# Moving two attention levels' copies from VectorE to ScalarE, another way to the decay powers, and a separate interleaving for each slot

## The diff under test

Levels of attention a are taken in the order 32, 64, 4, 8, 16. The first two (PLAIN) are copied by ACT in three instructions without a mask, the other three by DVE with one as before. The powers of w come from two ramps (a scan of ones and its reverse) and two exponentials on ACT, in place of doublings on DVE. The low parts of the weights of attention b and the scaling of wbo go from POOL to DVE, and from the slot "first" to the slot "a1_f0" of the first pass. The low part of w1 is made in two halves. The order of attention a's steps is another, every slot of both passes has a string of its own, and the strings of the slots that were there before are others.

```diff
-LEVELS = range(2, 7)
+LEVELS = (5, 6, 2, 3, 4)
+PLAIN = 2
...
-STEPS_A = ["a_mix", "a_proj", "a_norm", "a_scale", "a_qkT", "a_kst", "a_ks", "a_klev0", "a_prod0", "a_q0", "a_klev1", "a_prod1",
-           "a_z0", "a_u", "a_q1", "a_lev0", "a_zero", "a_state", "a_qp2", "a_prod2", "a_cp0", "a_r0", "a_qp3", "a_klev2",
-           "a_cp1", "a_klev3", "a_klev4", "a_lag0", "a_z1", "a_qp4", "a_prod3", "a_lev2", "a_cp2", "a_qst", "a_r1", "a_lag1",
-           "a_ylag1", "a_cp3", "a_r2", "a_lag2", "a_lev4", "a_den", "a_ylag2", "a_ylag3", "a_cp4", "a_rden", "a_gr", "a_y",
+STEPS_A = ["a_mix", "a_proj", "a_norm", "a_scale", "a_qkT", "a_kst", "a_klev0", "a_q0", "a_q1", "a_zero", "a_klev1", "a_ks",
+           "a_prod0", "a_lev0", "a_qp2", "a_u", "a_prod1", "a_state", "a_cp0", "a_klev2", "a_prod2", "a_klev3", "a_qp3", "a_prod3",
+           "a_z0", "a_r0", "a_qp4", "a_cp1", "a_lag0", "a_z1", "a_lev2", "a_cp2", "a_r1", "a_lag1", "a_qst", "a_r2",
+           "a_cp3", "a_lag2", "a_klev4", "a_ylag1", "a_ylag2", "a_lev4", "a_cp4", "a_den", "a_rden", "a_y", "a_ylag3", "a_gr",
...
-STEPS_S = ["s_set", "s_w0", "s_pow", "s_mask", "s_w1", "s_lo0", "s_lm", "s_w2", "s_lo2", "s_split", "s_end"]
-
-
-PHASES = {"first": ((STEPS_M, 0), (STEPS_A, 0), (STEPS_S, 0), (STEPS_M, 1)), "a1_f0": ((STEPS_A, 1), (STEPS_F, 0), (STEPS_N, 0)),
+STEPS_S = ["s_mask", "s_set", "s_w0", "s_pow", "s_lo0", "s_lm", "s_w1", "s_lo2", "s_lo1", "s_end"]
+STEPS_W = ["s_w2", "s_w3", "s_lo3", "s_lo4", "s_lo5"]
+
+
+PHASES = {"first": ((STEPS_M, 0), (STEPS_A, 0), (STEPS_S, 0), (STEPS_M, 1)), "a1_f0": ((STEPS_A, 1), (STEPS_F, 0), (STEPS_N, 0), (STEPS_W, 0)),
           "b0_f1": ((STEPS_B, 0), (STEPS_F, 1), (STEPS_N, 1)), "b1_g0": ((STEPS_B, 1), (STEPS_F, 0), (STEPS_M, 0)),
           "a0_g1": ((STEPS_A, 0), (STEPS_F, 1), (STEPS_M, 1)), "g1": ((STEPS_F, 1),)}
+PHASES.update({"a3_f2": ((STEPS_A, 1), (STEPS_F, 0), (STEPS_N, 0)), "b2_f3": PHASES["b0_f1"], "b3_g2": PHASES["b1_g0"][:2]})
+SLOTS = (("a1_f0", "b0_f1", "b1_g0", "a0_g1"), ("a3_f2", "b2_f3", "b3_g2", "g1"))
 TURNS = {
-    "first": "2000122211112111231111111112111111111111132111111321121111121111111",
-    "a1_f0": "0101001011100010110000101110011001110100001111011011100001010100000100002000000200020",
-    "b0_f1": "0000101000000100111101100111010001010001000011100001010000110110110100000000011100000001000200000020"
+    "first": "220001321111132122111122211111121111113111111111111111111111111111",
+    "a1_f0": "010100100000011111000011111001003001001001000101000001011110111000000111100103000200233320",
+    "b0_f1": "1001000001000010011111010110001010000010000110010001000001010110000000010100100100001011100100020020"
              "0002000",
-    "b1_g0": "0000100010000101100110101101000100001100001100001010000110111010100001000001101001002001000000000000"
-             "0100202",
-    "a0_g1": "0011001010111000001010210111010001110000010110011000100010100011001000000100110001202",
+    "b1_g0": "0001000100001001111001100111100021010100110100010110000000000101011000010000101110000000010020000000"
+             "0002000",
+    "a0_g1": "0001010000010001111010011010000100100001110001100000100011010011011211000100001010122",
+    "a3_f2": "1010001111111000001110011111111111000000000011110011001000010000001000000200000200020",
+    "b2_f3": "0100010000100010110110110110010100010001001001110000101000100111001100000000011100000000100020000002"
+             "0002000",
+    "b3_g2": "0010010000100010110011010110011001100001000011100001010000101010111000010000011100000000100000000000"
+             "0000",
 }
...
-                slot(ORDER["a1_f0"], False)
-                slot(ORDER["b0_f1"], False)
-                slot(ORDER["b1_g0"], True)
-                if it < B // 2 - 1:
-                    slot(ORDER["a0_g1"], True)
-                else:
-                    slot(ORDER["g1"], True)
+                for name in SLOTS[it]:
+                    slot(ORDER[name], "g" in name)
...
+            def s_pow():
+
+                act.wait_ge(S("ramps"), 1)
+                act.activation(wpow[:, :], down[:, :], ACT.Exp, scale=decay[:, 0:1]).then_inc(S("powers"), 1)
+                act.activation(wrev[:, :], up[:, :], ACT.Exp, scale=decay[:, 0:1]).then_inc(S("powers"), 1)
 
             def s_w(i):
 
                 if i == 0:
                     act.wait_ge(S("w1_in"), 16)
-                    act.activation(w1h[:, :, :], w1in, ACT.Copy).then_inc(S("w_hi"), 1)
-                elif i == 1:
-                    act.wait_ge(S("wb_in"), WB_IN)
-                    act.activation(wbvh[:, :], wbvin, ACT.Copy).then_inc(S("w_hi"), 1)
+                    act.activation(w1h[:, :, :], w1in, ACT.Copy).then_inc(S("w1_hi"), 1)
+                    return
+                act.wait_ge(S("wb_in"), WB_IN)
+                if i == 1:
+                    act.activation(gwhs, gw[:, :].unsqueeze(1).broadcast_to([P, 4, E]), ACT.Copy).then_inc(S("gw_hi"), 1)
+                elif i == 2:
+                    act.activation(wbvh[:, :], wbvin, ACT.Copy).then_inc(S("wbv_hi"), 1)
                 else:
-                    act.activation(gwhs, gw[:, :].unsqueeze(1).broadcast_to([P, 4, E]), ACT.Copy).then_inc(S("w_hi"), 1)
 
                     dst = wqkh[:, :, :].rearrange("p g (h u f) -> p (g h) u f", u=2, f=FB)
                     src = wqkin.rearrange("p a (h f) -> p (a h) f", f=FB)
                     for u in range(2):
-                        act.activation(dst[:, :, u, :], src, ACT.Copy).then_inc(S("w_hi"), 1)
+                        act.activation(dst[:, :, u, :], src, ACT.Copy).then_inc(S("wqk_hi"), 1)
...
+            def a_cp(i):
+
+                if i >= PLAIN:
+                    return
+                if i == 0:
+                    act.wait_ge(S("a_pmat"), k.at("a_pmat", 1))
+                act.wait_ge(S("a_levf"), k.at("a_levf", 2 * HA))
+                n = 2 ** LEVELS[i]
+                blocks = P // (2 * n)
+                for b in range(blocks):
+                    r = slice(2 * n * b, 2 * n * b + n)
+                    d = banks[r, 0:HA, i % 2 * HALF:(i % 2 + 1) * HALF].rearrange("p h (c b n) -> p h c b n", b=blocks, n=n)[:, :, :, b, :]
+                    ins = act.activation(pmat[r, :, :, 2 * n * b + n:2 * n * (b + 1)], d, ACT.Copy)
+                ins.then_inc(k.gives("a_levp"), 1)
...
+                elif i == PLAIN:
+                    pe.wait_ge(S("a_levp"), k.at("a_levp", PLAIN))
                 else:
-                    pe.wait_ge(S("a_levd"), k.at("a_levd", i))
+                    pe.wait_ge(S("a_levd"), k.at("a_levd", i - PLAIN))
...
+                if k.it == 0 and i == 0:
+                    pe.wait_ge(S("w1_lo"), 2)
...
-                dve.memset(wpow[:, 0:1], 1.0)
-                settled(dve.memset(wrev[:, P:P + 1], 1.0))
+                dve.memset(ones[:, :], 1.0)
+                settled(dve.memset(minus[:, :], -1.0))
+                settled(dve.tensor_tensor_scan(down[:, :], ones[:, :], minus[:, :], 1.0, ALU.mult, ALU.add))
+                ts(up[:, :], down[:, :], -1.0, -float(P), ALU.mult, ALU.add).then_inc(S("ramps"), 1)
...
-            def s_pow():
-                dve.wait_ge(S("w"), 1)
-                copy(wpow[:, 1:2], decay[:, 1:2])
-                settled(copy(wrev[:, P - 1:P], decay[:, 1:2]))
-                n = 1
-                while n < P:
-                    w = wpow[:, n:n + 1]
-                    ts(wpow[:, n + 1:2 * n + 1], wpow[:, 1:n + 1], w, None, ALU.mult)
-                    settled(ts(wrev[:, P - 2 * n:P - n], wrev[:, P - n:P], w, None, ALU.mult))
-                    n *= 2
-                dve.memset(tick[:, :], 0.0).then_inc(S("powers"), 1)
-
             def s_lo(i):
 
-                if i == 0:
-                    dve.wait_ge(S("w_hi"), 1)
-                    tt(w1l[:, :, :], w1in, f32(w1h[:, :, :]), ALU.subtract)
+                if i == 1:
+                    dve.wait_ge(S("gw_hi"), 1)
+                    dve.wait_ge(S("dve_setup"), setup[0])
+                    tt(gwls, gw[:, :].unsqueeze(1).broadcast_to([P, 4, E]), f32(gwhs), ALU.subtract)
+                    copy(b2z[0:E, :], b2r[:, :]).then_inc(S("setup_done"), 1)
+                elif i in (0, 2):
+                    r = slice(i // 2 * (NT // 2), i // 2 * (NT // 2) + NT // 2)
+                    dve.wait_ge(S("w1_hi"), 1)
+                    tt(w1l[:, r, :], w1in[:, r, :], f32(w1h[:, r, :]), ALU.subtract).then_inc(S("w1_lo"), 1)
+                elif i == 3:
+                    dve.wait_ge(S("wbv_hi"), 1)
+                    tt(wbvl[:, :], wbvin, f32(wbvh[:, :]), ALU.subtract).then_inc(S("b_split"), 1)
+                elif i == 4:
+                    dve.wait_ge(S("wqk_hi"), 2)
+                    hi = wqkh[:, :, :].rearrange("p g (h u f) -> p (g h) u f", u=2, f=FB)
+                    lo = wqkl[:, :, :].rearrange("p g (h u f) -> p (g h) u f", u=2, f=FB)
+                    src = wqkin.rearrange("p a (h f) -> p (a h) f", f=FB)
+                    for u in range(2):
```

(52 more changed lines are left out.)

## The computation

```python
x = x + attn_a(layernorm(x))
x = x + moe(layernorm(x))      # softmax gate, top 2 of 8 experts, relu(x @ w1 + b1) @ w2 + b2
x = x + attn_b(layernorm(x))   # causal, 16 heads, Taylor exponential of q.k, RMS norm
x = x + moe(layernorm(x))
...
# attn_a: xq, xk, xv, xg mix each token with the one before it; 4 heads of 32
q_exp = exp(rmsnorm(xq @ Wq.T, norm_scale)); k_exp = exp(rmsnorm(xk @ Wk.T, norm_scale))
v = xv @ Wv.T; g = sigmoid(xg @ Wg.T)
w = exp(-exp(time_decay))
# for each token t:
A = w * A + k_t * v_t;  z = w * z + k_t;  S_t = q_t . A
att = g * S / sum(q_exp * z)
return att @ Wo.T
```

## Baseline

| what | value |
|---|---|
| median of 3 runs | 624.56 us (622.0 to 624.75) |
| profiled execution, its own time | 622.64 us |
| its span in the profile | 620.9 us |
| mean granted TensorE clock | 0.957 |
| TensorE matmul busy | 545.5 us (88%) |
| VectorE (DVE) busy | 389.6 us (63%) |
| ScalarE (ACT) busy | 272.6 us (44%) |
| GpSimd (POOL) busy | 218.8 us (35%) |

### Profiler output for the unedited kernel

One profiled execution on the slowest core, in us unless ns is written; L12 is line 12 of the kernel. 1 busy time (PEld: TensorE's weight loads), 2 busy tenths in 40 slices (PEclk: granted clock), 3 DMA queues, 4 the chain that ended last, 5 costly groups with the idle time before them and its releaser, 6 DMA issues. The chain is left out here.

```text
span 620.9 us, 11444 instructions
## 1 busy us (share of the span) xinstructions
PE 545.5 (88%) x4352; PEld 414.3 (67%) x4352; DVE 389.6 (63%) x979; ACT 272.6 (44%) x629; POOL 218.8 (35%) x206
## 2 busy tenths in 40 slices
PE   2786899799999899997899699789999989999596
PEld 1565587576757666767588578567676866767385
DVE  6876747964556745476766764875555874556621
ACT  2501531376651676632522434057754267651232
POOL 5554256202335003352274226601334301435133
PEclk9756999999999999998999799999999999999799
DMA  8000000000000000001000100000000000000000
GB/s 288 24 2 0 2 1 1 1 2 1 2 1 1 1 1 2 1 3 34 1 1 3 34 1 1 1 2 1 1 2 2 1 1 1 1 2 1 17 2 17
DMA packets 6645, 7.10 MB, mean 11 GB/s; under 512 B 696, under 2 KB 5824, under 8 KB 6336
## 3 DMA queue, kind: packets, MB, share of 16 engines
q1 hardware_dynamic: 6592, 6.38, 3.1%
HBM read 5.33 MB, written 1.05 MB: 10 GB/s over the span
## 5 line engine op out<-in xcount | busy, mean ns | idle before, releaser
L885 PE MATMUL banks<-w,big 128*128 128x128 f32 x1024 | 126.0, 276 | 1.4 <-DVE big L1265 0.9
L885 PEld LDWEIGHTS banks<-w,big 128*128 128x128 f32 x1024 | 121.6, 192 | 7.6 <-issue 3.1
L680 ACT ACTIVATE big<-banks,cols 128x512 f32<-128x512 f32 x128 | 88.0, 702 | 78.8 <-PE banks L758 77.8
L590 POOL TENSOR_TENSOR x<-x,big 128x512 f32<-128x512 f32 x32 | 41.7, 1303 | 197.8 <-DVE x L1256 138.0
L756 PE MATMUL banks<-fxh,w1h 128*128 128x512 f32 x128 | 60.2, 470 | 4.3 <-ACT big L680 4.1
L941 PE MATMUL banks<-big 128*64 128x512 f32 (+3 forms) x384 | 57.0, 439 | 0.0
L590 POOL TENSOR_TENSOR x<-x,part 128x512 f32<-128x512 f32 x28 | 35.8, 1279 | 59.2 <-DVE part L1265 59.0
L595 POOL TENSOR_TENSOR rr<-ssv,mhalf 128x16 f32<-128x16 f32 x16 | 46.6, 2912 | 24.7 <-DVE ssv L1326 24.7
L713 ACT ACTIVATE big<-banks 128x512 f32<-128x512 f32 (+1 forms) x96 | 45.1, 546 | 18.3 <-PE banks L926 18.3
L757 PE MATMUL banks<-fxl,w1h 128*128 128x512 f32 x128 | 51.0, 399 | 0.0
L758 PE MATMUL banks<-fxh,w1l 128*128 128x512 f32 x128 | 50.7, 396 | 0.0
(11 more groups left out here) (222 smaller groups left out, 1045.0 us busy)
## 6 DMA issues: line engine op xcount, KB each, us to landing
x<-in_x SPq DMA_DIRECT2D x4, 256.0 KB, 3.1
big<-in_w1L SPq DMA_DIRECT2D x1, 1024.0 KB, 5.8
w<-in_w2L SPq DMA_DIRECT2D x1, 1024.0 KB, 10.6
result<-xout SPq DMA_DIRECT2D x4, 256.0 KB, 2.3
big<-in_WbvT SPq DMA_DIRECT2D x1, 512.0 KB
wbo<-in_WboT SPq DMA_DIRECT2D x1, 512.0 KB
xn<-in_x SPq DMA_DIRECT2D x2, 256.0 KB, 10.4
wa_all<-in_WaT SPq DMA_DIRECT2D x1, 320.0 KB, 3.7
```

The costliest lines, as they stand in the source:

```text
L590: pool.tensor_tensor(y[:, :, :], x[:, :, :], part[n % 2], ALU.add).then_inc(k.gives("f_acc"), 1)
L680: act.activation(hbuf[:, i % HBUF, :], bank_of(use)[:, :], ACT.Relu, bias=b1c[:, i:i + 1]).then_inc(drained(use), 1)
L885: ins = mm(bank_of(use)[:, cs(c)], hbuf[:, i % HBUF, cs(c)], w2[:, i, :], start=(i == 2 * n), stop=(i > 2 * n))
```

## Timing with the edit

The kernel needs nearly the same time, 0.37% more.

The changed kernel takes 625.67 us (median of 20 runs, 622.13 to 630.19) against 622.91 us for the kernel before on the same chips: a ratio of 1.0037, 95% interval 1.0021 to 1.0053. It is slower by 0.4%, where 617 us and faster were forecast. The profiled execution has a span of 623.8 us, against 620.9 us before, which is the difference to be explained.

The account below looks back on a forecast made before the run. TensorE was taken to bound the kernel, so only waits and half-clock matmuls could yield gains. The terms summed as 624.6 - 3.5 + 0.5 - 2 - 4.5 = 615 us, forecast as 617 us for new waits, range 605 to 629.

Parts of the forecast that it names:

- the new turns take away a tenth of 44.8 us of waits: In every slot after the opening, reordered turns gain 4.5 us of TensorE's waits, mostly at the norm handovers (20.6 us).
- The opening: In the opening, DVE ends about 5.5 us lighter, giving back 3.5 of TensorE's 14.9 us of waits after the first matmul.
- The ScalarE copies: In the slots, three ACT copies (2.2 us) replace two masked DVE copies (2.5 us), shrinking TensorE's waits: 2 us back.
- the feared way to slower: ACT copies ahead of Relus and exponentials, plus a worse order: 9 us new waits against 3 gained, 631 us; slower 0.20.
- The moved weight steps: In the first a1_f0, the moved low parts and the scaling cost DVE 3.4 us: 0.5 us lost.
- the reserve of 2 us put on for new waits: Over the whole kernel, new turns also open new waits, so the sum of 615 us was forecast as 617 us.

## Looking back

### Why the prediction was wrong, and where it was right

The forecast was 617 us and faster; the kernel takes 625.67 us, 0.4% above the 622.91 us of before.

**The main cause.** The new order of steps and turns costs more than the rest of the change saves. With every other part of the change kept and only the old orders put back behind the opening (the weight steps then stand in the middle of the first slot behind it), the kernel takes 617.57 us, a ratio of 0.9922 to the kernel before. So the new orders cost 625.67 - 617.57 = 8.1 us by the medians, 7.7 us by the spans (623.8 and 616.1 us), and 7.2 us by the two ratios to the kernel before (1.0037 and 0.9922), as the two kernels were timed in different sessions. TensorE is busy for 544 us in both, so in sum the difference is idle time of TensorE. The orders of the three attention a slots behind the opening carry the larger part: with the old orders everywhere else, the new ones there cost 6.2 us, and the new turns of the attention b slots alone cost 2.8 us.

**The step that failed: the new turns take away a tenth of 44.8 us of waits, 4.5 us, mostly at the norm handovers.** They added 7 to 8 us, and more than half of it at just those handovers: TensorE's wait for the normalised x rose from 20.6 to 25.7 us, where it is 20.8 us with the old orders. Most of this is in one place. At the end of the first slot behind the opening the last expert now comes so late that TensorE waits 4.26 us for the normalised x, where it waits 0.5 us with the old orders. The granted clock falls to 0.50 in this wait and stays there for about 10 us; the next slot's matmuls take 84.6 us, where the same turns on the full clock take 82.9 us. Nothing in the rows of before said which way a new order would go; the 4.5 us was a share of a sum, with no chain read off the new strings. The two strings side by side show it: between the norm's statistics and its normalised x the old one has six steps of attention a, two of them with matmuls (the last level and the denominator); the new one has two, the gate's factor (a_gr) and the gated attention (a_att), and neither has a matmul. That this wait is the way by which the order costs is read off the trace and is not shown by taking it away: with the last experts moved ahead of the last levels the wait falls to 0.5 us, but two others, of 2.2 and 4.3 us, open, and the kernel takes 629.3 us. Which single turns of the attention b slots cost their 2.8 us stays open, and in the attention a slots the step order and the turns were not tried apart.

**The opening: right in its sign, mis-sized, and by another mechanism.** The step was that VectorE gets 5.5 us lighter there and so 3.5 of TensorE's 14.9 us of waits behind the first matmul come back. VectorE got 5.6 us lighter (42.15 to 36.56 us), but these waits fell only to 13.7 us, and the first matmul came 0.8 us later. The opening became 5.2 us shorter as the matmuls' busy time fell by 4.85 us, with the mean granted clock up from 0.74 to 0.89; the sum had no term for the clock. A lighter VectorE is not enough for this: with all five levels copied on VectorE again, its busy time in the opening is still 2.7 us below that of before, yet the clock is 0.76 and the opening 2.0 us longer than before, so the opening's new order of steps and its new way to the powers save nothing without the ScalarE copies. The opening's new order was not tried apart from them in the other direction. What parts that kernel from the changed one is one wait for a masked copy, 3.2 us, ahead of the second pair of levels, with the matmuls behind it on the half clock for longer.

**The ScalarE copies: right in their sign, far too small for the opening, and not seen in the slots.** The expectation was 2 us in the slots behind the opening. With all five levels copied on VectorE in the new order the kernel takes 635.8 us, so the copies, with the two masks that they make needless, are worth 10.1 us there. By the spans it is 7.6 us, 7.3 of them in the opening, where the copies shorten both the waits and the time on the half clock; that profile is of the fastest of four runs, and where the rest lies is not shown. With the ScalarE copies kept and the old orders put back, the slots behind the opening take 563.2 us together, against 563.3 us in the kernel before, so there the copies gave back no more than what the moved weight steps and the clock took. The three copies of one sequence cost 2.2 us of ScalarE, as forecast. Of the feared way to slower, the worse order came true, and the Relus and exponentials held up by the copies did not.

**The moved weight steps: not the cause, their size open.** 0.5 us was allowed. In the profile TensorE waits 0.82 us for the last of them. With them in the middle of that slot the kernel takes 627.2 us, 1.5 us more, so their place at the end is not the cause of the loss. No run leaves their VectorE work (3.3 us) out of that slot, so what it costs in all is not shown.

Without the term for the turns and without the reserve of 2 us put on for new waits, the sum comes to 5 us saved, and the change without its reordering measured 5.6 us (623.12 to 617.57 us in one session). This fits in part by luck: the opening gave 4.7 us in place of 3.5, and the slots 0.1 us in place of 1.5. The forecast of faster stood on an order that had not been examined.

### What to carry to other kernels

When a change comes with a new interleaving, put the two orders beside each other at each handover and count what work the bounding engine has while the others make what it will wait for; a percentage of the old waits says nothing about the sign. Try the relief of an engine and the reordering apart: here one was worth 5 us and the other cost 7 to 8 us, and the sum looked like a change that does next to nothing. Where the bounding engine runs on half clock, look at its busy time and not only at its waits, as the gain may come out there.

### What the runs showed of the hardware that was not expected

The clock does not follow from the longest wait alone. In the kernel with the old orders put back behind the opening, the same handover comes twice, with the same matmuls and waits for the same producers. The first time by the timeline of TensorE and then by a window, with the granted clock at 1.00:

```profile
101.14 1.12 PE L833 MATMUL banks<-big 32*128 32x64 f32 x32 [1.28 <-DVE pbuf L1196]
104.26 0.91 PE L851 MATMUL banks<-big 128*128 128x128 f32 x6 [0.94 <-DVE pbuf L1196]
...
108.62 1.16 PE L862 MATMUL banks<-wa_all,big 128*128 128x128 f32 x8 [1.27 <-DVE big L1217]
```

```profile
104.00:106.00 2.00, 1.74 (x38) 1.56 (x38) 1.93 (x6) 0.00 (x0) 1.50 (x3) 1.00 0.04 8
```

The second time, behind a wait of the same 1.28 us, it falls to 0.50 and stays there for about 10 us; the later waits are shorter, as the matmuls between them are longer. Again the timeline and then the windows:

```profile
389.61 1.12 PE L833 MATMUL banks<-big 32*128 32x64 f32 x32 [1.28 <-DVE pbuf L1196]
392.72 1.62 PE L851 MATMUL banks<-big 128*128 128x128 f32 x6 [0.74 <-DVE pbuf L1196]
```

```profile
394.00:396.00 2.00, 2.00 (x34) 1.43 (x33) 1.71 (x6) 0.00 (x0) 0.03 (x1) 0.50 0.00 0
...
398.00:400.00 2.00, 2.00 (x9) 2.00 (x10) 1.21 (x3) 0.00 (x0) 0.00 (x0) 0.50 0.03 8
```

The first slot is 56.6 us long and the second 58.8 us, with matmuls busy for 49.9 and 53.7 us. The two have the same turns but for the five weight steps, which only the first has; what decides between the two clocks was not tried.

ScalarE copied 1024 elements of 64 partitions from PSUM in 1005 ns and 512 elements of 32 partitions in 588 ns, where VectorE's masked copy of 1024 elements took 1268 ns. The Trainium skill, "ScalarE: Activation LUTs", "What ACT_TABLE_LOAD costs", gives an ACTIVATE with immediate operands as 186 ns and 0.833 ns for each element; an estimate from it is 1039 and 613 ns, and the trace agrees within 5%. In the kernel before a ScalarE copy of 1024 elements on all 128 partitions, from SBUF, took 1067 ns, so a copy on half of the partitions was hardly cheaper and no dearer.
